# A routed-expert network on one core: tokens gathered through an inverted slot table, one product shape, and the scan's output reordered

**Trace summary.** How to read it: one execution, slowest core, us unless ns; L and a number is a source line. 1 busy time by engine, 2 the same in 40 slices (tenths; PEclk the granted TensorE clock), 3 DMA queues, 4 the chain that set the end, 5 groups by cost and what they waited for, 6 DMA issues and landing times.

```text
span 812.2 us, 13209 instructions
## 1 busy us (share of the span) xinstructions
PE 655.9 (81%) x4834; PEld 569.6 (70%) x4834; DVE 502.1 (62%) x1280; ACT 355.1 (44%) x779; POOL 290.8 (36%) x288
## 2 busy tenths in 40 slices
PE   2349898988699638738899978799499999999994
PEld 2239665658698512217788867788399999999993
DVE  2278797886202875482887783447158687777851
ACT  0028744414342437324556643052035556555641
POOL 3632676754010205002333241302720345544533
PEclk9759997887799855558999999969789999999998
DMA  7800000233000392020000001002363577778733
GB/s 210 189 30 5 2 1 3 86 91 85 1 1 1 87 271 66 0 107 5 1 4 6 4 5 65 15 1 83 112 233 126 158 234 197 231 234 235 204 92 63
DMA packets 37062, 71.98 MB, mean 89 GB/s; under 512 B 6937, under 2 KB 27636, under 8 KB 34662
## 3 DMA queue, kind: packets, MB, share of 16 engines
q0 software_dynamic: 12528, 46.81, 19.9%
q1 hardware_dynamic: 24470, 24.33, 11.0%
HBM read 60.94 MB, written 10.67 MB: 88 GB/s over the span
## 4 chain that ended last, share of the span: by engine, by line
PE 56%; DVE 13%; ACT 5%; issue 4%; another core or an unknown queue 1%; DMA 1%; POOL 1%; POOLq 0%; SPq 0%; DVEq 0%; ACTq 0%
PE bank L1742 9%; PE bank L1709 4%; PE bank L1712 3%; PE bank L1713 3%; PE bank L1711 3%; PE bank L1710 3%; PE bank L1428 2%; PE bank L1670 2%; PE bank L1510 2%; PE bank L1580 2%; PE bank L1623 1%; PE bank L1455 1%; PE bank L1319 1%; DVE amx L2252 1%
## 5 line engine op out<-in xcount | busy, mean ns | idle before, releaser
L2309 DVE TENSOR_SCALAR big<-bank 128x256 f32<-128x256 f32 (+1 forms) x126 | 52.1, 414 | 64.2 <-PE bank L1713 45.1
L1215 ACT ACTIVATE big<-bank 128x256 f32<-128x256 f32 (+1 forms) x126 | 47.7, 380 | 61.9 <-PE bank L1713 44.1
L790 POOL TENSOR_TENSOR big<-big,arc 128x423 f32<-128x423 f32 (+1 forms) x48 | 37.8, 816 | 74.6 <-DVE arc L2272 74.6
L823 POOL DMA_INDIRECT total<-big,goal x32 | 54.1, 1691 | 23.3 <-ACT big L1205 14.4
L1709 PE MATMUL bank<-x_lead,w_lead 128*128 128x256 f32 x192 | 56.4, 294 | 0.0
L1712 PE MATMUL bank<-x_both,w_lead 128*128 128x256 f32 x192 | 54.5, 284 | 0.0
L1713 PE MATMUL bank<-x_both,w_rest 128*128 128x256 f32 x192 | 54.2, 282 | 0.0
L1711 PE MATMUL bank<-x_lead,w_rest 128*128 128x256 f32 x192 | 54.1, 282 | 0.0
L1710 PE MATMUL bank<-x_rest,w_lead 128*128 128x256 f32 x192 | 53.9, 280 | 0.0
L2320 DVE SCALAR_TENSOR_TENSOR big<-big 128x256 f32<-128x256 f32 (+1 forms) x126 | 50.0, 409 | 0.0
L1189 ACT CAST w_lead<-wreg 128x512 fp32r<-128x512 f32 x66 | 40.9, 620 | 12.1 <-PE bank L1713 11.2
(11 more groups left out here) (510 smaller groups left out, 2016.0 us busy)
## 6 DMA issues: line engine op xcount, KB each, us to landing
x_slots<-creg SPq DMA_DIRECT2D x2, 1552.0 KB, 21.7
big<-x_slots SPq DMA_DIRECT2D x16, 194.0 KB
big<-in_patches SPq DMA_DIRECT2D x1, 1536.0 KB, 7.9
areg<-in_e_gate_up SPq DMA_DIRECT2D x1, 1536.0 KB, 6.5
shared_lead<-in_e_gate_up POOLq DMA_DIRECT2D x1, 1536.0 KB, 7.0
wreg<-in_ffn_w SPq DMA_DIRECT2D x1, 1152.0 KB
ffw_lead<-in_ffn_w POOLq DMA_DIRECT2D x1, 1152.0 KB, 5.9
out<-total SPq DMA_DIRECT2D x2, 423.0 KB
```

What stands on the lines that cost most here:

```text
L823: pool.indirect_dma_start(out=total, in_=YS[:, j % 2, q * D:(q + 1) * D], in_offset=None, out_offset=bass.IndirectOffsetOnAxis(ap=goal[:, ...
L1215: nc.scalar.activation(GS[:, n % 3, 0:w], bank[2 * (n % 2)][:, 0:w], ACT.Silu).then_inc(S["g_silu"], 1)
L2309: v.tensor_scalar(UM[:, n % 3, 0:w], bank[2 * (n % 2) + 1][:, 0:w], 10.0, -10.0, ALU.min, ALU.max).then_inc(S["u_clip"], 1)
```

**Old kernel.**

| | us |
|---|---|
| time, median of three runs (816.0 to 817.53) | 817.29 |
| the profiled execution's own time | 814.4 |
| its span | 812.2 |
| busy: TensorE / VectorE / ScalarE / GpSimd | 655.9 / 502.1 / 355.1 / 290.8 |
| TensorE's mean granted clock, share of full speed | 0.874 |

**Reference program.**

```python
h = concat(patches(x) @ W + b, rosa_text(x_txt))
h = h + bidirectional_mamba2_and_ffn(ln(h))   # two scans, gate, RMS norm, out_w, gelu FFN, LN
h = h + quantized_ffn(ln(h))                  # both products on 8-bit fake-quantized values
h = h + attention(ln(h))                      # 12 heads of 64
h = h + moe(ln(h))

def moe(flat):                                # 8 experts, 2 per token, inner size 768
    scores = sqrt(softplus(flat @ gate_w)); top 2 of scores + gate_bias
    weights = scores of the two / their sum
    y = expert(flat, w1s, w2s, w3s)           # shared expert
    routed = sum over the 2 experts of weight * expert_e(flat)
    return y + routed                         # expert(x) = (silu(min(x@W1,10)) * clip(x@W3)) @ W2
```

**Patch.**

1. **Scan.** ScalarE makes the decay weights as six copies with a scale for all but iterations 0, 1 and 8 (`BY_POOL`), where POOL goes on. `out_w` is scaled by POOL in iteration 12. `add_squares(0)` moves behind the loop; `add_squares(1)` goes, and TensorE adds the three blocks itself in three one-column products a tile. ScalarE's squares of direction 1 come in two parts.
2. **Output of the scan.** Direction 0's products are separate (`out_project0`): tiles 0 and 1 inside iterations 14 and 15, tiles 2 and 3 right behind the loop, the rest behind the squares; VectorE scales them. Direction 1's follow (`out_project1`, ScalarE scales), with the first turn between tiles 5 and 6. Turns use their own banks. VectorE's rests come ahead of its work on the second FFN's weight.
3. **LayerNorm 1.** POOL normalises tiles 0 to 5.
4. **Quantized FFN.** Weights and tokens are padded with zeros to 128 rows, so that every product has 128 rows by 128. The six turns are taken out in two batches; VectorE casts the second token block.
5. **Attention.** The output product of tiles 0 to 6 is placed in iterations 6 to 8, its additions with it; the LayerNorm statistics follow tile by tile.
6. **Experts.** `x_slots`, its clearing, the 18 scatters and the loads go. SP writes the normalised tokens to DRAM (`x_rows`) at once. VectorE compares each slot number with its column and its chunk (`spread_step`), and 18 products in the fourth item give, for every slot, the token and its weight (`slot_meta`, once). POOL gathers each tile by two indirect DMAs of 128 rows, two tiles ahead.

```diff
@@ POOL, scan
+                if n in BY_POOL:
+                    decays(n)
...
+                if n == 12:
+                    pool.wait_ge(S["ld_inw"], 16 * 9)
+                    for k in range(2 * KD):
+                        pool.tensor_scalar(outw[:, k, :], outw[:, k, :], normw[:, k:k + 1], 1.0, ALU.mult, ALU.mult)...
@@ ACT, scan
+            def decays(n):
+                for h in range(NH):
+                    c = at + h * NB
+                    ins = nc.scalar.activation(W[:, n % 2, h, :], step_t, ACT.Copy, scale=dts[:, c:c + 1])
@@ PE, behind the scan
-            for d in range(2):
-                pe.wait_ge(S["sq_added"], d + 1)
...
+            for t in (2, 3):
+                out_project0(t)
+            pe.wait_ge(S["gm_ready"], len(ITS))
+            pe.wait_ge(S["sq_added"], 1)
+            for t in range(TT):
+                mm(bank[7][0:rows(t), 2 * t:2 * t + 1], SQ[:, 0, t * P:t * P + rows(t)], ones[:, 0:1], start=True, stop=True)
+            pe.wait_ge(S["sq_ready"], 3 * KD)
+            for t in range(TT):
+                for k in range(KD):
+                    last = mm(bank[7][0:rows(t), 2 * t + 1:2 * t + 2], SQ[:, KD + k, t * P:t * P + rows(t)], ones[:, 0:1],
+                              start=k == 0, stop=k == KD - 1)
...
+            for t in range(4, TT):
+                out_project0(t)
+            for t in range(6):
+                out_project1(t)
+            turn_normed(0)
+            for t in range(6, TT):
+                out_project1(t)
+            turn_normed(1)
+            turn_normed(2)
@@ PE, quantized FFN
-                mm(bank[n % 4][:, 0:CH], q1t[0:DB, 1, m * P:(m + 1) * P], UQ[0:DB, 1, c * CH:(c + 1) * CH],
+                mm(bank[n % 4][:, 0:CH], q1t[:, 1, m * P:(m + 1) * P], UQ[:, 1, c * CH:(c + 1) * CH],
...
-                    last = mm(bank[n][0:r, 0:CH], q2t[:, k, m * DA:m * DA + r], HQ[:, k, c * CH:(c + 1) * CH],
+                    last = mm(bank[n][:, 0:CH], q2t[:, k, m * P:(m + 1) * P], HQ[:, k, c * CH:(c + 1) * CH],
@@ PE, attention
+                if i >= 6:
+                    out_project(2 * (i - 6))
...
+                if i >= 6:
+                    out_project(2 * (i - 6) + 1)
@@ PE, experts
+                    if n == PLACED * KH + 2:
+                        pe.wait_ge(S["spread"], 3)
+                        for k in range(2 * TT):
+                            last = mm(o, SLOT_COL[0:r, k, :], SLOT_ROW[0:r, k, :], start=k == 0, stop=k == 2 * TT - 1)
@@ POOL, experts
-            for t in range(TT):
-                for k in range(2):
-                    pool.indirect_dma_start(out=x_slots, in_=XK[k][0:rows(t), t, :], in_offset=None, ...)
+            def gather(j):
+                for q in range(GCH):
+                    pool.indirect_dma_start(out=XG[:, j % 2, q * D:(q + 1) * D], out_offset=None, in_=x_rows, ...)
...
+            pool.wait_ge(S["slot_meta"], 3)
+            gather(0)
+            gather(1)
...
             for j in range(NTILE):
+                if j + 2 < NTILE:
+                    pool.wait_ge(S["slots_turned"], j + 1)
+                    gather(j + 2)
```

More of the change, by code:

```diff
@@ L437, in build @@
         TAIL = slice(L - 32, L)
+        BY_POOL = (0, 1, 8)
+        made_by = lambda n: (S["w_made"], 2 + BY_POOL.index(n)) if n in BY_POOL else (S["w_act"], 1 + sum(k not in BY_POOL for k in range(n)))
+        OP_BANK = (3, 3, 0, 0, 1, 1, 2, 2, 4)
+        TURN_BANK = ((3, 0, 1), (2, 4, 7), (3, 0, 1))
         HEADS = lambda d, u: slice(d * NH * 2 + u, d * NH * 2 + u + NH * 2 - 1, 2)
@@ L995, in _ @@
                         evac(1, 4 + k // 4, k % 4)
+                if n + 2 < len(ITS) and n + 2 not in BY_POOL:
+                    decays(n + 2)
                 if n == 0:
@@ L1633, in apply, with out_project @@
                                 last.then_inc(S["av_mm"], 1)
+            def out_project(t):
+                pe.wait_ge(S["av_out"], 2 * ((t * P + rows(t) - 1) // L + 1))
+                if t < 6:
+                    pe.wait_ge(S["proj_out"], FIRST_OUT + t - 1)
+                elif t == 6:
+                    pe.wait_ge(S["h_att"], 5)
+                o = bank[OUT_BANK[t]][0:rows(t), 0:D]
+                for k in range(KH):
+                    last = mm(o, OA[:, k, t * P:t * P + rows(t)], awo[:, k, :], start=k == 0, stop=k == KH - 1)
+                last.then_inc(S["wo_mm"], 1)
             pe.wait_ge(S["att_rest"], 7)
@@ L1661, in _ @@
                     scores(i + 1, 0)
+                if i == NB:
+                    out_project(6)
                 if i:
                     apply(i - 1)
-            pe.wait_ge(S["av_out"], 2 * NB)
-            for t in range(TT):
-                if t >= 4:
-                    pe.wait_ge(S["h_att"], t - 3)
-                o = bank[t % 4][0:rows(t), 0:D]
-                for k in range(KH):
-                    last = mm(o, OA[:, k, t * P:t * P + rows(t)], awo[:, k, :], start=k == 0, stop=k == KH - 1)
-                last.then_inc(S["wo_mm"], 1)
-            turn(3, XK[0])
+            out_project(7)
+            out_project(8)
+            turn(3, X)
             pe.wait_ge(ln_out, LN_BASE[4])
@@ L1762, in ln @@
             def ln(k):
-                for t in range(TT):
+                for t in range(TT if k < 3 else 0):
                     st.add(v.bn_stats(stats[:, t, :], H[:, t, :]))
@@ new lines, in slot_meta @@
+            def slot_meta():
+                o = bank[6]
+                dve.wait_ge(S["placed"], 1)
+                v.tensor_copy(share[:, :], o[:, CHUNKS:2 * CHUNKS]).then_inc(S["slot_meta"], 1)
+                st.add(v.tensor_copy(came[:, :], o[:, 0:CHUNKS]))
+                for q in range(GCH):
+                    st.add(v.tensor_scalar(spare[:, q:q + 1], qcol[:, :], float(T + 1 + q * P), None, ALU.add))
+                st.wait()
+                for q in range(GCH):
+                    part = slice(q, CHUNKS, GCH)
+                    st.add(v.tensor_scalar(gone[:, part], came[:, part], 0.0, spare[:, q:q + 1], ALU.is_equal, ALU.mult))
+                v.tensor_scalar(origin[:, :], came[:, :], -1.0, 0.0, ALU.add, ALU.max).then_inc(S["slot_meta"], 1)
+                st.wait()
+                v.scalar_tensor_tensor(out=goal[:, :], in0=came[:, :], scalar=-1.0, in1=gone[:, :], op0=ALU.add, op1=ALU.add)\
+                    .then_inc(S["slot_meta"], 1)
```

370 lines of the change are left out of this document (207 added, 163 removed).

**After the run.** Run time went down by 4.3%.

The changed kernel takes 781.78 us (median, 780.05 to 785.53) beside 817.41 us of the kernel before (816.00 to 818.73) measured with it: ratio 0.9571, 95% interval 0.9531 to 0.9611. That is 35.6 us less; the forecast was 771.7, in a range of 755 to 794. The profiled execution of the changed kernel took 782.75 us, span 780.9, so the two spans differ by 31.3 us, and the table divides these. A stage begins where TensorE's first instruction of it starts.

What follows compares the result with a forecast made beforehand. TensorE was taken as the bound (56% of the chain), full in the routed tiles, elsewhere at half clock or idle. Terms -10.4 + 0 - 12.5 - 9.0 - 13.7 = -45.6 on 814.4 us: 768.8, as median 771.7; range 755 to 794.

Steps and rivals of the forecast that it cites:

- "remote" waits: Shared experts: VectorE's waits naming nothing on the core, 11.2 us, read as the scatters' effect; their return beside gathers refutes the forecast.
- Scan, early iterations: Scan, 117 to 148 us: moving decay products off POOL saves half of TensorE's 4.8 us idle, -2.5 (0 to -5).
- Loop's end: End of the scan loop: `add_squares` moves away, L1947 shortens, two output tiles move in; -2.9 (-1.6 to -3.6).
- Scan's output: From the loop's end to the first FFN, 41 us: sums gone, waits hidden; -5 (-3.4 to -8.5).
- The sums are gone: Scan's output: TensorE's 3.21 us wait for VectorE's sums disappears, with 18 + 54 one-column instructions done on TensorE.
- half-clock case: Scan's output: one-column products at half clock take 15.7 us, the whole stretch 37.6 us; at full clock 32.5.
- Quantized FFN: Quantized FFN: batched turns -2.3, first product -4.2, second -6 by one product shape; sum -12.5 (-10 to -16).
- Attention: Attention's end: seven output tiles fill 6.6 us of TensorE's holes, next LayerNorm saves 2.4; -9.0 (-7 to -11).
- Shared items: Shared experts, 562.5 to 612.5 us: without the scatters' stalls the 50.0 us stretch becomes 37.9, -12.1.
- Rival 2: Shared experts: stalls come from code or weight transfers, not scatters; the 12.1 us stay, total 784; chance 0.17.
- Routed tiles: Routed tiles: two gathers a tile fit POOL's 5.17 us idle time, TensorE stays the bound; 0.
- third load: Experts: the 1.65 us wait for the third tile's load, behind `total`'s transfer on SP, goes.

Runs made afterwards that it cites:

- the early loads: Changed kernel with the weight loads of routed tiles 1 and 2 issued ahead of the first gathers: 776.55 us, 5.2 less than the changed kernel.
- both reductions first: Changed kernel with GpSimd's second and third quantized-FFN reductions ahead of its subtractions and clears for attention: 775.22 us, 6.6 less than the changed kernel.

**Why the prediction was right, and which steps failed.**

The direction and the range held; the gain was 35.6 us where 45.6 was forecast. One of the prediction's own signs of being wrong came true: the "remote" waits came back beside the gathers. That the total is no further off is in part luck, since terms missed on both sides cancel (below). By its own steps:

- **Scan, early iterations: the cause right, the size read from the wrong row.** I took half of TensorE's idle time, -2.5. Iteration 12 starts 62.9 us after the first product instead of 68.4: -5.5 (61.3 to 64.8 in the nine kernels with the same scan), and giving the decays back to GpSimd costs 5.8. But TensorE's idle time did not shrink: in iterations 5 to 8 it was 4.65 us before and is 5.35 now. At clock 0.77 the same 162 products counted as busy for 25.16 us, at 1.00 for 19.28, so the slower clock had covered a part of the waits. The idle time of an engine at half clock is no bound on what a wait costs.
- **Loop's end: right.** From iteration 12 to the end 18.5 us instead of 21.2, -2.7 with two output tiles in it and no idle time left on TensorE; forecast -2.9.
- **Scan's output: failed, -1.2 for -5, outside -3.4 to -8.5.** "The sums are gone" was wrong for direction 0: its sums moved from iteration 12 to behind the loop, and TensorE waits 2.27 us for them. The rest is near the half-clock case, 37.6 + 2.3 = 39.9, measured 39.8: the 72 one-column products took 14.6 us of the 15.7. The value between both clocks lay between two cases of which only one happens.
- **Quantized FFN: the mechanism right, a follower missed.** Turns -2.2, products -5.7 and -7.8 (forecast -2.3, -4.2, -6). The first gained more because ScalarE's 18 GELUs took 10.24 us in a row, 0.57 each, where I had read 0.62 from two of them. But +5.4 came back in the gap, where GpSimd's subtractions and pause had stood under the slower product. I had named ScalarE as what is late next and had not asked for the reduction behind it. The row was followed against a rule of the Trainium skill ("TensorE: Matmul & The Clock Gate", Part 3, The mechanism: weight loads overlap only between different row groups; the same section also lets a load into a background weight buffer go ahead, which the prediction left out), and the runs bear the row out: with all rows the same an instruction took 0.32 us at half clock instead of 0.43. Another page of the Trainium skill would have helped: "GPSIMD Engine Reference", 2.1 (Instruction dispatch), states some 6 us, measured 5.95, for the first call of freshly loaded code on GpSimd. The trace agrees in size ahead of a reduction (5.79, 6.04, 5.83 us) and shows more ahead of plain work (6.75); that code is loaded there no run shows, and DMA moved nothing in the gap (0.00 and 0 in its row). The 6.04 stood in the trace of before, nearly hidden.
- **From the second product to attention: +2.1, not foreseen.** VectorE's twelve range reductions began 1.4 us before the product's end (342.87, 344.28); now they begin at its end (326.03, 326.01). The work of a follower that lay beside the slow product lies behind the fast one. With the old shape this stage takes 28.1 us, 1.4 less, which fits. The other 0.7 us I did not trace.
- **Attention: right.** -7.0 and -2.0 for -6.6 and -2.4; undoing it costs 7.7.
- **Shared items: the cause right, a second one missed, -3.4 for -12.1.** The scatters were the cause, and cost what the sum had for them (16.8 us, 50.0 - 33.0 = 17.0 in the sum). But a second burst took their place: gathers and loads at one time, with 2.98 us of waiting and then half the clock, together 7.0 us by the early loads. The prediction priced the gathers on GpSimd's queue (0.95 us each, 1.25 with the gap, inside its 1.0 to 1.9) and not what their transfers meet. Rival 2 had named the burst of loads and had been set against "the routed stretch loads the same weights"; there, however, one tile is loaded at a time.
- **Routed tiles and third load: right.** TensorE 181.42 of 181.50, GpSimd idle 2.62 us a tile as worked out, the 1.65 us gone.

Between the profiled spans the shortfall is 14.3 us (45.6 - 31.3): 8.7 in the shared items, 3.8 in the scan's output, 5.4 and 2.1 behind the quantized products and 1.5 of chance at the start, against 2.8 more in the scan, 3.3 more in the two products and 1.0 at the end. Between the medians it is 10.0, since the profiled execution of before lay 3 us under its median and that of after 1 us over.

**What to carry to other kernels.**

When a stage is made faster, list every engine that worked under the slow stage and ask whether its work now ends last: here it was GpSimd with 11 us of work and a pause of 6 us, and VectorE's reductions. In this kernel it paid to keep GpSimd's reductions over partitions together, but its plain work behind them must then not lie beside a step of VectorE on the path: that took back 3.8 of 5.5 us. It paid to put the big loads where DMA is idle, not beside gathers, and to put work with many columns ahead of one-column products that can wait. And when an engine works at half clock, do not read the price of a wait from its idle time: the slow work fills it.

**What the runs showed of the hardware that was not expected.**

- TensorE busy does not mean that the clock rises: 16.00 of 16.00 us at 0.50 behind a wait of 2.34 us (decays on GpSimd), 15.43 of 15.50 at 0.50 with the old product shapes, while the new shape reached 1.00 in the middle of the same product.
- A one-column product took 0.11 us (18 in 2.02 us), 0.15 (36 in 5.48) or 0.20 (54 in 10.85), by when the clock fell.
- GpSimd paused 5.8 to 6.75 us between a reduction over partitions and plain work, in both directions. It is not the passage alone: in the changed kernel three casts follow the third reduction, and the pause stands behind them, ahead of the first sum. With both reductions first, where GpSimd had subtracted by then, it is gone from that place.

```profile
362.35 3.89 POOL L790 TENSOR_TENSOR H<-H,abo 128x1728 f32<-128x1728 f32 x1 [7.00 <-issue]
```

- Three normalising steps of VectorE took 4.76 us instead of 0.96 beside GpSimd's subtraction and clears, and went on when these had ended.
- Eighteen scatters of 128 rows cost other engines 16.8 us though they never asked for that data; four gathers beside four weight loads cost 7.0 us, and apart from each other nothing that could be seen.
